# Four PSUM banks for the projections, transposes inside the up products, and stacked router weights, in a feed-forward and sparse-attention kernel

### What does this kernel compute?

```python
def ffn(x):                                   # x: layer-normalised rows
    probs = softmax(x @ Wr.T)                 # Wr: 8 x 256
    h = gelu(x @ W1[7] + b1[7])               # 256 -> 1024, exact gelu
    return (h @ W2[7] + b2[7]) * probs[:, 7:8]
x = x + 0.5 * ffn(layernorm(x))
n = layernorm(x)
qkv = n @ w_qkv.T + b_qkv                     # Q and K are then rotated
iq, ik, iw = n @ w_iq.T + b_iq, n @ w_ik.T + b_ik, n @ w_iw.T + b_iw
# attention over the 64 best keys by sum_h iw_h * relu(iq_h . ik)
x = x + attention(...)
x = x + 0.5 * ffn(layernorm(x))
```

### Which lines change?

- The query, key, index and value projections go round four bank units (the two of `hp` and the two of `tp`) instead of two, with the waits on their readers changed to suit; the third query or key projection also waits for `xTl_set`, after which `tp` has been read.
- The transposes of the second normalised rows (`xn2` to `yT`) move from ahead of the router to behind the fourth up product. ScalarE's `split_high` of `yT` moves behind its sixth Gelu, and VectorE's `split_low` of `yT` behind its eighth `split_hidden`. TensorE's wait for `yTl_set` stays where it was, before the first down product.
- In both feed-forwards the router's high and low weights are stacked side by side as 16 columns. Per chunk one product with the high rows gives both partial results in 16 partitions, and one with the low rows adds to the first 8: four products for a group instead of six. The four small transposes of the result become four FP32 products with `fold`, a 16 x 8 matrix of two stacked identities, which transpose and add the halves.

```diff
@@ -88,8 +88,8 @@
         w.w1l = sb(outer, nc, "w1l", [P, DC, F], FP32R)
         w.w2h = sb(outer, nc, "w2h", [P, FC, D], FP32R)
         w.w2l = sb(outer, nc, "w2l", [P, FC, D], FP32R)
-        w.wrh = sb(outer, nc, "wrh", [P, DC, E], FP32R)
-        w.wrl = sb(outer, nc, "wrl", [P, DC, E], FP32R)
+        w.wr = sb(outer, nc, "wr", [P, DC, 2 * E], FP32R)
+        w.fold = sb(outer, nc, "fold", [2 * E, E])
         w.b1c = sb(outer, nc, "b1c", [P, FC])
         w.b2b = sb(outer, nc, "b2b", [P, D])
         w.ident = sb(outer, nc, "ident", [P, P])
@@ -138,7 +138,7 @@
         hf = buf("hf", [P, 2, GR])
         hh = buf("hh", [P, FC, GR], FP32R)
         hl = buf("hl", [P, FC, GR], FP32R)
-        rs = buf("rs", [E, GR])
+        rs = buf("rs", [2 * E, GR])
         re = buf("re", [P, RT, E])
         rx = buf("rx", [P, RT, E])
         rm = buf("rm", [P, RT])
@@ -205,6 +205,12 @@
         rp = bank("rp", [P, GR])
         rt = bank("rt", [P, RT, E])
         vo = rp[:].rearrange("p (c n) -> p c n", c=DC)
+        units = [hp[:, 0, :], hp[:, 1, :], tp[:, 0, :], tp[:, 1, :]]
+        UNIT_I, UNIT_IK, UNIT_V = NQK, NQK + DC, NQK + DC + 1
+
+        def unit(n):
+            return units[n % len(units)]
+
         yT = yp[:].rearrange("p r d -> p (r d)").rearrange("p (c n) -> p c n", c=DC)
 
         xa_loaded = count("xa_loaded")
@@ -428,17 +434,18 @@
                 pe.matmul(to, ll, rh, start=False, stop=False)
                 return pe.matmul(to, lh, rl, start=False, stop=stop)
 
-            def ffn_up(g):
+            def ffn_up(g, first=False):
                 pe.wait_ge(xTl_set, (g + 1) * DC)
                 if later(g):
                     pe.wait_ge(rs_set, g)
                 else:
                     pe.wait_ge(wr_set, 2)
+                    pe.wait_ge(const_set, 4)
                 if isinstance(g, int) and g == 1:
                     pe.wait_ge(vo_copied, DC + 1)
                 for c in range(DC):
-                    ins = three(rp[0:E, :], (w.wrh[:, c, :], w.wrl[:, c, :]), (xTh[:, c, :], xTl[:, c, :]),
-                                c == 0, c == DC - 1)
+                    pe.matmul(rp[0:2 * E, :], w.wr[:, c, :], xTh[:, c, :], start=(c == 0), stop=False)
+                    ins = pe.matmul(rp[0:E, :], w.wr[:, c, 0:E], xTl[:, c, :], start=False, stop=(c == DC - 1))
                 ins.then_inc(router_done, 1)
                 for f in range(FC):
                     if later(g) or f >= 2:
@@ -459,8 +466,11 @@
                     ins.then_inc(h_done, 1)
                     if f == 2:
                         for r in range(RT):
-                            ins = pe.transpose(rt[:, r, :], rs[:, r * P:(r + 1) * P], w.ident[0:E, 0:E])
+                            ins = pe.matmul(rt[:, r, :], rs[:, r * P:(r + 1) * P], w.fold[:], start=True, stop=True)
                         ins.then_inc(rt_done, 1)
+                    if f == 3 and not first:
+                        pe.wait_ge(xo_set, g * RT)
+                        transposes(g - 1, xn2, xn2_set, yT, yT_done)
 
             def ffn_down(g, r):
                 if r == 0 and later(g):
@@ -477,31 +487,31 @@
 
             def turned(n, lo, m, wh, wl):
                 for c in range(DC):
-                    ins = three(hp[0:m, n % 2, :], (wh[:, c, lo:lo + m], wl[:, c, lo:lo + m]),
+                    ins = three(unit(n)[0:m, :], (wh[:, c, lo:lo + m], wl[:, c, lo:lo + m]),
                                 (yTh[:, c, :], yTl[:, c, :]), c == 0, c == DC - 1)
                 return ins
 
             def project_qk(g, n):
-                if n >= 2:
-                    pe.wait_ge(qk_read, g * NQK + n - 1)
+                if n == 2 and (not isinstance(g, int) or g < NG - 2):
+                    pe.wait_ge(xTl_set, (g + 3) * DC)
                 turned(n, n * P, P, w.wqkh, w.wqkl).then_inc(qk_done, 1)
 
             def project_i(g):
                 for n in range(DC):
-                    pe.wait_ge(qk_read, g * NQK + 2 + n + 1)
-                    turned(n, n * P, P, w.wiqh, w.wiql).then_inc(i_done, 1)
-                pe.wait_ge(i_read, g * NI + 1)
-                turned(DC, 0, ID, w.wikh, w.wikl).then_inc(i_done, 1)
+                    pe.wait_ge(qk_read, g * NQK + n + 1)
+                    turned(UNIT_I + n, n * P, P, w.wiqh, w.wiql).then_inc(i_done, 1)
+                pe.wait_ge(qk_read, g * NQK + 3)
+                turned(UNIT_IK, 0, ID, w.wikh, w.wikl).then_inc(i_done, 1)
 
             def project_v(g):
                 for r in range(RT):
-                    if r < 2:
-                        pe.wait_ge(i_read, g * NI + 2 + r)
+                    if r == 0:
+                        pe.wait_ge(qk_read, g * NQK + 4)
                     else:
-                        pe.wait_ge(v_read, g * RT + r - 1)
+                        pe.wait_ge(i_read, g * NI + r)
                     rs_ = slice(r * P, (r + 1) * P)
                     for c in range(DC):
-                        ins = three(hp[:, (r + 1) % 2, 0:D + IH], (yTh[:, c, rs_], yTl[:, c, rs_]),
+                        ins = three(unit(UNIT_V + r)[:, 0:D + IH], (yTh[:, c, rs_], yTl[:, c, rs_]),
                                     (w.wvwh[:, c, :], w.wvwl[:, c, :]), c == 0, c == DC - 1)
                     ins.then_inc(v_done, 1)
 
@@ -523,10 +533,7 @@
                 ins.then_inc(vo_done, 1)
 
             def body(g, first=False, last=False):
-                if not first:
-                    pe.wait_ge(xo_set, g * RT)
-                    transposes(g - 1, xn2, xn2_set, yT, yT_done)
-                ffn_up(g)
+                ffn_up(g, first)
                 if not last:
                     transposes(g + 1, xn, xn_set, tp, xT_done)
                 if first:
@@ -592,15 +599,15 @@
                 if c == 0 and later(g):
                     act.wait_ge(iql_set, g)
                     act.wait_ge(i_stored, g * (4 * DC + 2) * 16)
-                act.activation(iqh[:, c, :], hp[:, c, :], ACT.Identity, bias=w.biqc[:, c:c + 1]).then_inc(iqh_set, 1)
-                act.activation(iqf[:, c, :], hp[:, c, :], ACT.Identity, bias=w.biqc[:, c:c + 1]).then_inc(i_read, 1)
+                act.activation(iqh[:, c, :], unit(UNIT_I + c), ACT.Identity, bias=w.biqc[:, c:c + 1]).then_inc(iqh_set, 1)
+                act.activation(iqf[:, c, :], unit(UNIT_I + c), ACT.Identity, bias=w.biqc[:, c:c + 1]).then_inc(i_read, 1)
 
             def index_keys(g):
                 act.wait_ge(i_done, g * NI + DC + 1)
                 if later(g):
                     act.wait_ge(ikl_set, g)
-                act.activation(ikh[:], hp[0:ID, 0, :], ACT.Identity, bias=w.bikc[:]).then_inc(ikh_set, 1)
-                act.activation(ikf[:], hp[0:ID, 0, :], ACT.Identity, bias=w.bikc[:]).then_inc(i_read, 1)
+                act.activation(ikh[:], unit(UNIT_IK)[0:ID, :], ACT.Identity, bias=w.bikc[:]).then_inc(ikh_set, 1)
+                act.activation(ikf[:], unit(UNIT_IK)[0:ID, :], ACT.Identity, bias=w.bikc[:]).then_inc(i_read, 1)
 
             def projected_high(g):
                 values_high(g)
...
@@ -621,6 +628,8 @@
                                    bias=w.b1c[:, f:f + 1]).then_inc(hf_set, 1)
                     if not later(g) and 2 <= f < 2 + WSPLIT:
                         down_high(f - 2)
+                    if f == 5 and before > 0:
+                        split_high(g - 1, yT, yT_done, yTh, yTh_set)
                     if f in (1, 3) and not last:
                         act.wait_ge(rstd_set, g + 2)
                         normalise(xa, shift, rstd, xn, xn_set, range(f - 1, f + 1))
@@ -654,8 +663,6 @@
                 normalise(xo, shift2, rstd2, xn2, xn2_set, range(2 * half, 2 * half + 2))
 
             def body(g, before=2, last=False):
-                if before > 0:
-                    split_high(g - 1, yT, yT_done, yTh, yTh_set)
                 ffn(g, before, last)
                 second_normalise(g, 0)
                 if before > 0:
@@ -764,6 +771,7 @@
                                base=0, pattern=[[-1, P]], channel_multiplier=1).then_inc(const_set, 1)
             pool.sem_clear(pool_step)
             pool.wait_ge(const_set, 3)
+            pool.tensor_tensor(w.fold[:], w.ident[0:2 * E, 0:E], w.ident[0:2 * E, E:2 * E], ALU.add).then_inc(const_set, 1)
             first_std(0)
             first_std(1)
             for n in range(WSPLIT):
@@ -856,7 +864,7 @@
                     dve.wait_ge(cs_loaded, (g + 1) * 16)
                 if n % 2 == 0 and (later(g) or n > 0):
                     dve.wait_ge(rot_set, 2 * g + n // 2)
-                bank = hp[:, n % 2, :]
+                bank = unit(n)
                 for t, k in ((rc, 0), (rsn, 1)):
                     ins = dve.scalar_tensor_tensor(t[:, n % 2, :], bank, w.bqkc[:, n:n + 1], cs[:, k, :],
                                                    ALU.add, ALU.mult)
@@ -875,7 +883,7 @@
                     dve.wait_ge(v_stored, g * 3 * 16)
                 for r in range(RT):
```

(12 more changed lines are left out.)

### Where does the old version spend its time?

The page is one execution under the profiler, slowest core; times in us unless marked ns, Lnnn a source line. Parts: engine busy times, 40 slices in busy tenths (PEclk is TensorE's granted clock), DMA queues, the critical chain, the costliest instruction groups (busy, mean ns, idle before and its releaser), DMA issues. The chain is left out here.

```text
span 2649.4 us, 52385 instructions
## 1 busy us (share of the span) xinstructions
PE 2465.0 (93%) x14188; PEld 2042.5 (77%) x14188; DVE 2117.4 (80%) x8953; ACT 1746.5 (66%) x2203; POOL 1394.0 (53%) x1302
## 2 busy tenths in 40 slices
PE   7999999999469999999999999999999996999999
PEld 5887878878358877777777777777777775888888
DVE  6778777787269999889998899998899994676665
ACT  5455454554368888788887888887888882343443
POOL 3233324323477778777777787776777770000000
PEclk9999999999779999999999999999999998999999
DMA  4346556566832111341112511113411110122121
GB/s 121 98 139 184 146 159 173 134 180 159 235 105 49 48 48 48 83 143 48 48 48 64 170 43 44 46 46 95 143 48 48 48 40 30 56 71 63 55 63 48
DMA packets 231560, 239.58 MB, mean 90 GB/s; under 512 B 43872, under 2 KB 176992, under 8 KB 231008
## 3 DMA queue, kind: packets, MB, share of 16 engines
q1 hardware_dynamic: 231520, 239.10, 32.5%
HBM read 142.43 MB, written 96.60 MB: 90 GB/s over the span
## 5 line engine op out<-in xcount | busy, mean ns | idle before, releaser
L1634 ACT ACTIVATE relus<-zp 128x1024 f32<-128x1024 f32 x512 | 510.4, 1022 | 158.4 <-PE zp L1528 157.0
L1528 PE MATMUL zp<-ik,iq 128*128 128x512 f32 x2048 | 546.1, 405 | 73.5 <-DMA iq<-iq_scratch 68.2
L1528 PEld LDWEIGHTS zp<-ik,iq 128*128 128x128 f32 x2048 | 382.7, 192 | 159.6 <-issue 60.2
L1789 DVE MAX8 cand<-sc 128x8 f32<-128x32 f32 x4096 | 401.7, 186 | 0.0
L1742 POOL TENSOR_TENSOR u<-u,tie 128x512 f32<-128x512 f32 x256 | 327.4, 1300 | 10.7
L1750 POOL TENSOR_TENSOR u<-u,relus 128x512 f32<-128x512 f32 x256 | 329.0, 1309 | 1.3 <-ACT relus L1641 1.3
L1746 POOL TENSOR_TENSOR u<-u,relus 128x512 f32<-128x512 f32 x256 | 326.9, 1299 | 0.0
L1641 ACT ACTIVATE relus<-relus,iwp 128x1024 f32<-128x1024 f32 x256 | 295.2, 1153 | 21.8 <-DMA iwp<-iw_scratch 9.9
L1513 PE MATMUL op<-v,pTh 128*128 128x256 f32 x1024 | 304.0, 297 | 1.7 <-DVE pTl L1773 0.7
L1515 PE MATMUL op<-v,pTh 128*128 128x256 f32 x1024 | 285.7, 279 | 0.0
L1514 PE MATMUL op<-v,pTl 128*128 128x256 f32 x1024 | 285.5, 279 | 0.0
(11 more groups left out here) (203 smaller groups left out, 6543.3 us busy)
## 6 DMA issues: line engine op xcount, KB each, us to landing
iq<-iq_scratch SPq DMA_DIRECT2D x128, 256.0 KB, 3.9
qT<-qT_scratch SPq DMA_DIRECT2D x64, 256.0 KB, 3.9
kT<-kT_scratch SPq DMA_DIRECT2D x64, 256.0 KB, 4.6
v<-v_scratch SPq DMA_DIRECT2D x32, 512.0 KB, 9.4
xaa<-in_x SPq DMA_DIRECT2D x16, 512.0 KB, 3.5
xra<-in_x SPq DMA_DIRECT2D x16, 512.0 KB, 6.5
csa<-in_cs_t SPq DMA_DIRECT2D x16, 512.0 KB, 6.2
x_scratch<-xoa SPq DMA_DIRECT2D x16, 512.0 KB, 5.5
```

The source lines that it names most:

```text
L1528: ins = pe.matmul(zp[:, n % 2, k * KN:(k + 1) * KN], iq[:, part, head, :], ik[:, keys], start=(part == 0), stop=(part == 1))
L1634: act.activation(relus[:, head, keys], zp[:, n % 2, :], ACT.Relu).then_inc(relu_set, 1)
L1789: n = step(dve.max(ranks[:, g, :], quads[:, g // (BLOCK // GRP), g % (BLOCK // GRP), :, :]))
```

### How fast was the old version?

| | us |
|---|---|
| median of 3 runs | 2645.2 (2644.59 to 2651.45) |
| the profiled execution | 2651.15, its span 2649.4 |
| TensorE busy in the span | 2465.0 (93%) |
| VectorE busy | 2117.4 (80%) |
| ScalarE busy | 1746.5 (66%) |
| GpSimd busy | 1394.0 (53%) |
| TensorE busy, 275 to 325 us (first feed-forward) | 48.62 of 50 |
| VectorE busy, 275 to 325 us | 37.73 of 50 |
| TensorE busy, 2300 to 2649 us (second feed-forward) | 344.10 of 349 |
| granted TensorE clock, both stretches | 1.00 |
| granted TensorE clock, 670 to 710 us (end of the first stage) | 0.71 |

### What happened to the run time?

Slower: a run takes 0.82% more time than it did.

The changed kernel took 2668.4 us (median of 4 runs, 2666.6 to 2671.1), beside 2646.1 us for the kernel before (median of 4 runs too, 2644.6 to 2651.5): a ratio of 1.0082, 95% interval 1.0064 to 1.0099. It is slower by 22 us, outside the predicted range.

The account below looks back on a forecast made before the run. The prediction took TensorE to bound the kernel in both feed-forwards, with slack on VectorE. Router -5, banks -31, new stand +40 and end of the first stage -1 gave +3 us: 2648 us, range 2631 to 2662.

Parts of the forecast that it names:

- the router's term: Router, both feed-forwards: 0.47 us less for two products, 0.3 us more for FP32 fold; net 0.17 us, 5 us over 32 groups.
- the banks: Index and second value projections: four banks remove nearly all of 2.1 us of waits a group, about 31 us over 15 groups.
- the wait and its size: Before the first down product: TensorE stands for VectorE's low split, some 2.6 us a group, 2.7 with ScalarE's later Gelus.
- the moved transposes: Second transposes behind the up products: the new stand before the first down product costs about 40 us over 15 groups.
- rival for "slower": ScalarE's two extra splits and VectorE's backlog make the stand 3.5 us, 12 us more, 2660 us; slower by over 0.3%: 0.29.
- the end of the stage: End of the first stage: it may gain 1 us.
- The forecast of "no change": Whole kernel: the terms sum to +3 us, so the time hardly changes; within 0.3% was given 0.45.
- two large terms: First stage, 15 groups: -31 us for bank waits removed and +40 us for the new stand, said to cancel.
- the transposes only move: Second transposes, moved behind the fourth up product: the move of the transposes themselves was given no term in the sum.

### Why was the prediction wrong?

**The main cause.** The kernel became 22 us slower because a new wait of TensorE, 2.54 us in each of 15 groups and 38 us in all, took back the whole gain of the four banks (36 us by themselves), while a lower clock (8 us) and the new router (9 us by itself) came on top. TensorE stands in each of these groups until VectorE has made the low part of the second transposes. The change moved that step behind the eighth hidden split in VectorE's order and left TensorE's wait in front of the first down product. The trace of the changed kernel shows 35.2 us of this wait, 3.33 us from the transposes to the first down product where 0.79 stood. With the move of the transposes and their splits alone the kernel took 2698.8 us, 51 us more than before. With the whole change but the low split behind the sixth hidden split, the wait was gone from the steady groups and the kernel took 2630.6 us, 38 us less than the changed kernel and faster than the one before.

**Which steps failed.** The forecast was +3 us, with 2662 us as the upper end, and the change was +22 us. Of the 19 us between them the router's term is 14 (5 us less forecast, 9 us more measured) and the lower clock, which had no term, 8; the banks gave 4 us more than was said. That makes 18.

**Right: the wait and its size.** The prediction had VectorE free for the split about 1.2 us after TensorE wanted to start the down products, with 1.3 us of work then, and gave 2.6 to 2.7 us a group. Measured: 2.54 us, 38 us over 15 groups. It is plain addition of the ends of two in-order queues.

**Wrong: the wait costs more than its length.** The prediction took 40 us for the moved transposes, and the move alone cost 51 us. What was missing is TensorE's clock. Around the end of 3.3 us with nothing but the transposes and the wait, the granted clock fell in some groups: 0.77 over the first 2.5 us of products, which went from 0.12 us apart to 0.21, and the group took 1.53 us more. In the changed kernel's trace that was so in five groups, about 8 us; with the move alone in 14 groups, 21 us, while a wait on the two banks went and gave some 0.9 us a group back. With the low split behind the seventh hidden split, and so 2.08 us from transposes to product instead of 3.33, it was so in none. The Trainium skill, "TensorE: Matmul & The Clock Gate", Part 1, says that a gate passes half of the pulses or all, "based on how busy the PE has been recently"; the trace agrees, with 1.2 GHz (0.21 us for 256 columns) after the quiet stretch. Part 4 of the same page adds that transposes do not count as busy in the same way. The traces agree so far: the clock fell behind 0.8 us of transposes and 2.5 us of wait, and, in the last group with the move alone, behind 3.2 us of wait without any transpose; in other groups of the changed kernel the same 3.3 us passed without a fall. The prediction's rival for "slower" had the wait growing to 3.5 us; it did not grow, so the time came from another mechanism than the one named.

**Wrong: the router's term had the wrong sign.** The prediction took 0.47 us off a group for two products and put 0.3 us on for the fold, 5 us less over 32 groups. With the router's part alone the kernel took 9 us more (ratio 1.0038). The two products are worth what was said: 0.47. The fold costs 0.64 us, twice the estimate: four transposes took 0.34 us from start to start, the eight records of the four FP32 products 0.98. That makes +0.17 us a group, some 5 us over both feed-forwards. Measured in the trace with the router's part alone are +0.33 us a group in the first and +0.31 in the second. The rest is no part of the computation, and it is accounted for only in part: the 32 bytes of the fold matrix move the later buffers, and with an unused buffer of that size in the kernel before, a group of the second feed-forward takes 0.26 us more, but one of the first 0.04 less. So the two causes do not simply add up, and what makes the extra 0.16 us in the first feed-forward is open; there the down products are quicker and the query and key projections, with the wait before the index projection, slower (6.7 to 6.8 us instead of 6.5).

**Right: the banks.** Four units instead of two were to remove 2.1 us of waits a group, 31 us, and 1 us at the end of the stage. Alone they took 2.20 us off a group and 35.8 us off the kernel (2612.0 us, ratio 0.9872); TensorE then had no idle time from 200 to 400 us. The term was only a little small.

**The sum.** Predicted -5 - 31 + 40 - 1 = +3 us. Measured for the parts alone: +9 - 36 + 51 = +24, and for the whole +22. The terms were off by +14 us (router), -4 (banks, with the end of the stage) and +11 (moved transposes). That the parts add up to almost the whole is in part luck: with the move alone the clock fell in 14 groups (21 us) and a bank wait went (13 us), while in the whole it fell in five (8 us) and there was no bank wait left to go. The forecast of "no change" was the small difference of two large terms, and a miss of some 10 us in one of them and of 14 in the small router term was enough. The chances gave 0.29 to slower; the range ended at 2662 because it held neither a fall of the clock nor a router that costs.

**What the moved transposes gave up.** The prediction said "the transposes only move". Even with the wait gone that is not quite so. Where they stood, between the value products and the router, they gave VectorE 0.79 us to read the values before the bank pair is written again. Without them, with a router 0.55 us shorter and with the low split behind the sixth hidden split, the first up product waited 0.8 us in 12 groups, 9.1 us in all; VectorE was also 0.7 us later with the values than with four banks alone. No run parts these three. That kernel, at 2630.6 us, is 19 us above the one with four banks alone, of which the router by itself accounts for 9: no run here shows a gain from moving the transposes. In the changed kernel the wait does not show: VectorE is through with the values at 346.76, 0.29 us before the first up product, and that the long wait lets it catch up is the likely reason.

**What stays open.** Why the clock falls in exactly every third group in the changed kernel and in 14 of 15 with the move alone, with the same wait, is not shown. Nor is why a shift of 32 bytes makes the down products slower in one stage and faster in the other.

### What carries over to other kernels?

When a producer step is moved later in one engine's order, look for the consumer's wait and add up both queues to that point; a wait left in place turns the move into idle time, here 2.5 us a group. Put the step where its inputs are just ready, not behind the loop: the low split two places earlier made 38 us. Price a small FP32 product by records and not by columns, and measure each part of a change alone when its large terms have opposite signs, since the banks by themselves were worth 36 us, and the rest gave back all of that and 22 us more.

### What did the runs show of the hardware?

- The clock of TensorE can fall after a wait, not only during it: in the changed kernel it was granted in full over the 3.3 us of transposes and wait, and the lower level came about 1.3 us into the products that followed, in every third group at the same wait. With the move of the transposes alone the lower level came 0.3 us into the products of one group (granted 1.00 up to 244.00, 0.50 from 244.35, the first product at 243.98), and in the last group just before the first product.
- An FP32 product of 16 rows by 8 columns is two records of about 0.12 us each from start to start; a transpose of 8 rows by 8 columns, in the kernel before, is one of 0.085 us.
- The place of buffers sets the pace of dense products by some per cent: 32 bytes more in front of them, and 96 products of 256 columns took 11.59 us instead of 11.28, while the first three of the eight up products of the same group (18 products of 512 columns) took 4.21 us instead of 4.29.
- VectorE's addition or subtraction of two 128x512 operands took 0.68 us alone and 1.76 us while GpSimd ran its own subtractions. In the kernel before, up to 660 us, 27 of 58 such instructions ran beside one of these and each took over 1.2 us; the other 31 took under 1 us each. The Trainium skill, "SBUF — State Buffer", section "SBUF: two separate sides", has the two engines share a port pair that one locks for an instruction and that blocks the other; the two rows agree with it.
